# An adaLN block on eight cores: gates made in the middle, output weights scaled by the gate, part of the out-projection moved forward

## The chip, the cores and the metric

The kernel runs on the 8 cores of one Trainium2 chip. Each core owns four tiles of 128 tokens of one of the four batch entries (the two cores of an entry take alternate tiles) and works without exchange with the others. The metric is the device time of the slowest core in microseconds (us). Below, PE is TensorE, DVE VectorE, ACT ScalarE, POOL GpSimd and SP the engine that issues the DMAs.

## What is computed

```python
x = L0_attn_x                                        # (4, 1024, 1024)
mod = (_silu(L0_c) @ L0_wmod).reshape(4, 6, 1, -1)
sa, ca, ga, sb, cb, gb = (mod[:, i] for i in range(6))
ga = (2 * (ga >= 0) - 1) * jnp.maximum(jnp.abs(ga), 0.25)   # gb alike
h = _layernorm(x) * (1 + ca) + sa
x = x + ga * attention(h)      # 16 heads of 64, causal softmax, ctx @ Wo.T + bo
h = _layernorm(x) * (1 + cb) + sb
x = x + gb * ffn(h)            # h @ W.T + b + top-2 of 8 LoRA experts
```

## The kernel before

Every matrix product is made at float32 accuracy out of three float32r products of rounded parts: hi by hi, hi by lo, lo by hi. So each weight and each activation is split: ACT copies a tile into its "hi" part, and DVE or POOL subtracts to get "lo".

Block one (`attention_phase`) has a first part (layernorm of all rows, the modulation's columns, the first projections) and then a loop over 8 pairs of heads, n = 0 to 7, each with slots j = 0 to 10. A unit u (one head, one query tile) has its scores in slot u, its transposes in slot u + 2 and its context product two or more slots later. Between these PE runs projections for this pair and the next (`PLAN`, `parts_of`, `project`, L533): five units of 24 matmuls per pair, numbered Q = 0, K = 1 and 2, V = 3 and 4, where 2 and 4 use the second half of the normalized rows `hT`. Each unit goes through one bank `psZ` (psX) and one copy `Zs` (`copy_z`, L742). All engines run in program order. On DVE a unit takes `row_max` (L877), `normalize` (L887) and `pt_lo` (L895); on ACT `exps` (L707) and `pt_hi` (L719). POOL splits weights (`split_w`, L445).

The modulation's late vectors (GA, CB, SB, GB) are summed on DVE from `wlate` (`late_sum`, L938), 4 slices per pair, and one vector is complete every two pairs. `late_columns` (L626) turns it into a column per partition with 8 float32 matmuls, which the trace shows as 16.

In pair 7 the out-projection starts. `Wo_in` lies where `hT` was, so SP waits for all projections before it loads it (L404, L408), ACT makes `Wo_hi` in slots 3 to 7 (`WO_PLAN`, L860) and POOL `Wo_lo` (L460). Of the eight half tiles of the out-projection, each 24 matmuls, three are made in block one (`OUT_PLAN`, `output_projection`, L647).

Block two (`feed_forward_phase`) starts when all engines have ended block one. PE makes the second half of tile 1, then the gate row of GA (`gate_rows`, L1218: a matmul of ones with a diagonal matrix, which DVE makes from the columns, L1393 to L1402), tile 2, the gate row of GB, tile 3 with the transposes of tile 0's norm between (L1205, L1227), and then four feed-forward tiles (L1244 and on). DVE adds the bias (L1415), multiplies by the gate (L1425), adds to x (L1428), takes statistics (L1431, L169 to L186), normalizes (L1448), splits three of eight feed-forward weights (L1137) and tile 0's h (L1522). POOL splits the other five and the LoRA weights (L1137, L1188), all after ACT's hi parts (L1350). The first feed-forward tile waits for all weights and for tile 0's h.

Of the kernel before, what the change touches and what calls it, by code (L numbers as in the profile page):

```python
# [16 lines left out]
F32 = mybir.dt.float32  # L17
F32R = mybir.dt.float32r
# [28 lines left out]
COL = {SA: 0, CA: 1, SB: 2, CB: 3, GA: 4, GB: 5}  # L47
LATE = (GA, CB, SB, GB)
# [9 lines left out]
def unit_chunks(u):  # L58
# [17 lines left out]
FIRST_V = 16  # L76
# [13 lines left out]
WO_PLAN = {3: (0, 1), 4: (2, 3), 5: (4, 5), 6: (6,), 7: (7,)}  # L90
# [31 lines left out]

def planned(n, unit):

    pair = n if unit >= V0 else n + 1
    return None if pair == PAIRS or (pair == 0 and unit < FIRST_UNITS) else pair


def parts_of(n, slot):

    if n == PAIRS - 2 and slot == SLOTS - 1:
        return [(n + 1, V0, 0, ZMM)]
    if n in (0, PAIRS - 1) and slot < 3:

        first = FIRST_V if n else ZMM
        return [(n, V0 + 1, 0, first)] if slot == 0 else [(n, V0 + 1, first, ZMM)] if slot == 1 and n else []
# [52 lines left out]
def attention_phase(nc, x, c, wearly, wlate, wqkv, wo, w, lb, other_limit, mod_cols, identf, ones, ctxT, Wo, wo_at, ahead,  # L189
                    banks):  # L190
# [4 lines left out]
    with ExitStack() as ctx:  # L195
# [3 lines left out]
        def sem(name):  # L199
# [41 lines left out]
        Zs = sb("Zs", [P, HALF])  # L241
# [16 lines left out]
        def psum(name, shape):  # L258
# [10 lines left out]
        psO_first = ((psZ, psS[0]), (psS[1],))  # L269
# [24 lines left out]
            [sem("late_in0"), sem("late_in1")], sem("late_acc"), sem("late_cols"), sem("late_copied"))  # L294
# [1383 lines left out]
```

## Time and profile before

| | us |
|---|---|
| median of 3 runs (lowest, highest) | 576.42 (574.94, 576.93) |
| the profiled execution | 575.23 |
| its span on the slowest core | 573.4 |
| busy: PE, DVE, ACT, POOL | 510.0, 402.0, 270.9, 125.0 |

The profile shows one execution on the slowest of the eight cores, all times in us from the start of its span. A view named "timeline" lists start, duration, engine, line, operation, tiles written and read, and in brackets the idle time before it and who ended that. L numbers are lines of the kernel before.

### The profile page before, as it was taken

Reading aid. Unit: us, or ns where it says so; the run is one execution under the profiler, and the core shown is the slowest. Engines: PE = TensorE matmul, PEld = TensorE weight load, DVE = VectorE, ACT = ScalarE, POOL = GpSimd, SP = SyncE. Lnnn points to the kernel's source line nnn. Section 1 sums busy time; section 2 is a strip of 40 time slices with the busy share of each in tenths; the row PEclk is TensorE's granted clock in tenths of the full one; section 3 lists DMA queues with packets and bytes.
Section 4 is the critical chain, followed back from the end, with each engine's and each line's share of the span. In section 5 each row is a group of like instructions: output and inputs, shape, how many; then the busy total and the mean of one; then the engine's idle time right before and its main releaser. Section 6 shows DMA issues by size and latency. Waiting matters only on the chain. (4 is left out here: it accounts for less than half of the span.)

```text
span 573.4 us, 7443 instructions; the slowest of 8 cores (564.9 to 573.4 us)
## 1 busy us (share of the span) xinstructions
PE 510.0 (89%) x2712; PEld 427.1 (74%) x2712; DVE 402.0 (70%) x722; ACT 270.9 (47%) x503; POOL 125.0 (22%) x67
## 2 busy tenths in 40 slices
PE   0477789999999999999999999999887959699995
PEld 0365667878888888878888888888665837499995
DVE  3999557756855965974884784675486189878854
ACT  1556645645554654753664573545393144122320
POOL 1034631111110301201111111100079056100220
PEclk9979897999999999999999999999977988899999
DMA  7995043501512332242241150230297070110011
GB/s 210 336 347 170 1 143 123 171 13 66 170 52 73 116 107 73 88 133 75 75 147 63 53 179 1 75 109 2 77 290 276 1 239 1 38 38 1 38 39 71
DMA packets 16292, 61.34 MB, mean 107 GB/s; under 512 B 2304, under 2 KB 2688, under 8 KB 15232
## 3 DMA queue, kind: packets, MB, share of 16 engines
q1 hardware_dynamic: 16256, 60.87, 32.8%
q8 instruction: 22, 0.36, 0.3%
q14 instruction: 14, 0.11, 0.1%
HBM read 54.57 MB, written 2.10 MB: 99 GB/s over the span
## 5 line engine op out<-in xcount | busy, mean ns | idle before, releaser
L545 PE MATMUL psX<-hT_hi,W_hi 128*128 128x512 f32 x280 | 114.9, 410 | 0.7 <-ACT Zs L742 0.7
L545 PE MATMUL psX<-hT_lo,W_hi 128*128 128x512 f32 x280 | 110.6, 395 | 0.0
L545 PE MATMUL psX<-hT_hi,W_lo 128*128 128x512 f32 x280 | 110.3, 394 | 0.0
L445 POOL TENSOR_TENSOR W_lo<-W_in,W_hi 128x1024 fp32r<-128x1024 f32 x21 | 50.1, 2387 | 251.2 <-ACT W_hi L780 251.2
L719 ACT ACTIVATE PT_hi<-psT 128x512 fp32r<-128x512 f32 (+1 forms) x96 | 47.1, 526 | 52.3 <-PE psT L510 51.9
L895 DVE TENSOR_TENSOR PT_lo<-psT,PT_hi 128x512 fp32r<-128x512 f32 (+1 forms) x96 | 54.1, 590 | 12.0 <-ACT PT_hi L719 12.0
L545 PEld LDWEIGHTS psX<-hT_hi,W_lo 128*128 128x128 f32 x280 | 53.0, 189 | 11.2
L545 PEld LDWEIGHTS psX<-hT_hi,W_hi 128*128 128x128 f32 x280 | 53.2, 190 | 9.9 <-ACT Zs L742 1.1
L510 PE MATMUL psT<-identf,Pb 128*128 128x128 f32 x320 | 49.6, 285 | 12.3 <-DVE Pb L887 10.1
L887 DVE TENSOR_SCALAR Pb<-Pb,rinv 128x256 f32<-128x256 f32 (+1 forms) x64 | 59.8, 934 | 0.3
L545 PEld LDWEIGHTS psX<-hT_lo,W_hi 128*128 128x128 f32 x280 | 53.3, 190 | 8.9
L510 PEld LDWEIGHTS psT<-identf,Pb 128*128 128x128 f32 x320 | 37.4, 146 | 20.5 <-DVE Pb L887 13.6
L742 ACT ACTIVATE Zs<-psX 128x512 f32<-128x512 f32 x35 | 20.9, 598 | 63.6 <-PE psX L545 63.6
L529 PE MATMUL psPV<-PT_hi,Vs 128*128 128x256 f32 x192 | 48.2, 287 | 0.3 <-DVE Vs L922 0.3
L877 DVE TENSOR_REDUCE negmax<-psA 128x1 f32<-128x256 f32 (+1 forms) x32 | 22.0, 688 | 35.0 <-PE psA L495 34.5
L530 PE MATMUL psPV<-PT_lo,Vs 128*128 128x256 f32 x192 | 45.9, 285 | 0.0
L877 DVE TENSOR_REDUCE negmax<-psB 128x1 f32<-128x512 f32 (+1 forms) x32 | 30.4, 949 | 21.6 <-PE psB L495 21.5
L938 DVE SCALAR_TENSOR_TENSOR mod_acc<-late_w,c_silu,mod_acc 128x1024 f32<-128x1024 f32 x28 | 38.6, 1378 | 2.1 <-DMA late_w<-in_wlate 2.0
L529 PEld LDWEIGHTS psPV<-PT_hi,Vs 128*128 128x128 f32 x192 | 37.5, 195 | 1.9 <-DVE PT_lo L895 1.3
L530 PEld LDWEIGHTS psPV<-PT_lo,Vs 128*128 128x128 f32 x192 | 37.8, 197 | 0.0
L707 ACT ACTIVATE Pb<-psB,negmax 128x512 f32<-128x512 f32 (+1 forms) x32 | 28.9, 904 | 16.5 <-DVE negmax L877 16.5
L707 ACT ACTIVATE Pb<-psA,negmax 128x256 f32<-128x256 f32 (+1 forms) x32 | 22.1, 692 | 26.3 <-DVE negmax L877 26.3
(264 smaller groups left out, 1036.4 us busy)
## 6 DMA issues: line engine op xcount, KB each, us to landing
late_w<-in_wlate SPq DMA_DIRECT2D x32, 512.0 KB, 4.8
W_in<-in_wqkv SPq DMA_DIRECT2D x23, 512.0 KB, 4.4
early_w<-in_wearly SPq DMA_DIRECT2D x16, 512.0 KB, 17.7
Ww_in<-in_w SPq DMA_DIRECT2D x4, 1160.0 KB, 16.6
xn<-in_x SPq DMA_DIRECT2D x8, 512.0 KB, 14.8
Qx<-Qs SPq DMA_DIRECT2D x16, 256.0 KB, 3.5
Wo_in<-in_wo SPq DMA_DIRECT2D x4, 1024.0 KB, 12.3
xt<-in_x SPq DMA_DIRECT2D x4, 512.0 KB, 10.6
```

The source lines that it names most:

```text
L445: pool.tensor_tensor(out=W[1][:, part, :, :], in0=W_in[:, n % 2, :, :], in1=W[0][:, part, :, :].bitcast(F32), op=ALU.subtract).then_inc(w_ ...
L510: last = pe.transpose(psT[i % 2][:, t * P:(t + 1) * P], Pb[:, u % 2, (k0 + t) * P:(k0 + t + 1) * P], identf[:, :])
L529: pe.matmul(psPV[:, q], v, hi[:, k, q], start=k == 0, stop=False)
L530: last = pe.matmul(psPV[:, q], v, lo[:, k, q], start=False, stop=k == tiles - 1)
L545: last = pe.matmul(out, weight, moving, start=i == 0, stop=i == ZMM - 1)
L707: act.activation(Pb[:, u % 2, 0:width], psS[u % 2][:, 0:width], ACT.Exp, bias=negmax[:, u:u + 1], accum_out=rowsum[:, u:u + 1]).then_inc(e ...
L719: act.activation(hi[:, k0:k0 + nk, q:q + P], psT[i % 2][:, 0:nk * P].rearrange("p (k q) -> p k q", q=P), ACT.Copy).then_inc(pthi_done, 1)
L742: act.activation(Zs[:, :], psZ[:, :] if pair else first_bank[unit], ACT.Copy).then_inc(zs_done, 1)
L877: dve.tensor_reduce(negmax[:, u:u + 1], psS[u % 2][:, 0:key_tiles(u) * P], AX.X, ALU.max, negate=True).then_inc(max_done, 1)
L887: dve.tensor_scalar(Pb[:, u % 2, 0:width], Pb[:, u % 2, 0:width], rinv[:, u:u + 1], None, ALU.mult).then_inc(norm_done, 1)
L895: dve.tensor_tensor(lo[:, k0:k0 + nk, q:q + P], psT[i % 2][:, 0:nk * P].rearrange("p (k q) -> p k q", q=P), hi[:, k0:k0 + nk, q:q + P].bit ...
L938: ins = dve.scalar_tensor_tensor(out=acc[:, :], in0=late_w[:, i % 2, :], scalar=c_silu[:, k:k + 1], in1=acc[:, :], op0=ALU.mult, op1=ALU.add)
```

## The change

The two gates are now the first two late vectors. At the end of pairs 1 and 3 ACT and DVE split the sum itself into hi and lo rows, and in pairs 2 and 4 two float32r products of ones with each half row broadcast and sum it in `psPV` (`gate_row`), ACT copies it out doubled, and DVE forms the gate in three steps in slots 7 to 9. The gate chain and the fp32 gate rows of block two are gone.

The last pair's projections are made in the order K1, V1, Q, K0, V0. V1 goes to a second copy, `Zv`. The second half of `hT`, now stored by halves, is thus free in pair 6, and the 4 MB of `Wo_in` are loaded there, first half before and second half behind the swap of Q. POOL multiplies `Wo_in` by the gate (8 instructions) before the splits. The bias is scaled by the gate once. All of tiles 0 and 1 (four half tiles) is projected in block one: hi parts of pairs 0 to 6 in slots 3 to 7, each added by DVE into x in SBUF (`add_part`), which holds x plus the scaled bias (`add_bias`); the rest in slots 8 to 10 and behind. ACT makes `Wo_hi` in slots 2 to 4 of pair 7 and the context's hi parts in slots 1 and 2; POOL also makes the context's lo parts of tiles 2 and 3 there. In block two DVE adds the bank to x, no gate is multiplied, POOL adds the bias to tiles 2 and 3 before its weight splits, and the loads of these x tiles come first on SP. The first feed-forward tile waits for `po_free` at its start.

```diff
+COL = {SA: 0, CA: 1, SB: 2, CB: 3}
+LATE = (GA, GB, CB, SB)
+ROWS = 2
...
-WO_PLAN = {3: (0, 1), 4: (2, 3), 5: (4, 5), 6: (6,), 7: (7,)}
+WO_PLAN = {2: (0, 1), 3: (2, 3, 4), 4: (5, 6, 7)}
...
+OUT_PLAN = {3: ((0, DONE[0:3]),), 4: ((0, DONE[3:7]),), 5: ((1, DONE),), 6: ((2, DONE),), 7: ((3, DONE),)}
+REST_PLAN = {8: (0,), 9: (1,), 10: (2, 3)}
...
+CONTEXT_SLOTS = {1: (0, 1), 2: (2, 3), 9: (4,), 10: (5,)}
+GATE_SUM_SLOTS = (7, 8, 9)
...
+LAST_ORDER = (2, 4, 0, 1, 3)
+LAST_NEXT = {3: (2, 12), 4: (2, 12), 5: (4, 24), 6: (0, 12), 7: (0, 12), 8: (1, 12), 9: (1, 12)}
+LAST_OWN = {0: 12, 1: 6, 2: 6}
...
+        hT = [[nc.alloc_sbuf_tensor_at(f"hT_{n}{half}", [P, KT, HALF], F32R, offset=wo_at + (2 * half + i) * H_BYTES)
+               for half in range(2)] for i, n in enumerate(("hi", "lo"))]
...
+                load_late(n, LATE_SLOTS[2])
+                if n + 2 < PAIRS:
+                    load_w(n + 2, 1)
+                load_late(n, LATE_SLOTS[3])
+                if n == PAIRS - 3:
+                    sp.wait_ge(gates_ready, ROWS)
+                    sp.dma_start(bo_b[:, :], bo.broadcast_to([P, E])).then_inc(bo_in, 16)
+                    sp.dma_start(LB_in[:, :], lb).then_inc(lb_in, 16)
+                if n == PAIRS - 2:
+                    sp.wait_ge(z_done, z_count(n + 1, V0 + 1))
+                    load_wo(0)
+                    load_wo(2)
+                swap_q(n + 1)
...
+            sp.wait_ge(z_done, z_count(PAIRS - 1, 1))
+            load_tile(0)
+            load_late(PAIRS - 1, LATE_SLOTS[2])
+            sp.wait_ge(z_done, z_count(PAIRS - 1, V0))
+            load_tile(1)
             sp.wait_ge(w_ready, 3 * PAIRS)
             sp.wait_ge(scores_done, val(PAIRS - 1, UNITS, 0))
...
+            pool.wait_ge(gates_ready, 1)
+            for k in range(KT):
+                pool.wait_ge(wo_in[k // 2], 16)
+                pool.tensor_tensor(out=Wo_in[:, k, :], in0=Wo_in[:, k, :], in1=ga[:, :], op=ALU.mult
+                                   ).then_inc(wo_scaled, 1)
             for t in range(2):
                 split_context_lo(pool, t, clo_done)
             for k in range(KT):
                 pool.wait_ge(wo_hi, k + 1)
                 pool.tensor_tensor(out=Wo_lo[:, k, :], in0=Wo_in[:, k, :], in1=Wo_hi[:, k, :].bitcast(F32),
                                    op=ALU.subtract).then_inc(wo_lo, 1)
+            for t in range(2, OWN):
+                split_context_lo(pool, t, clo_done)
             pool.wait_ge(wo_lo, KT)
+            pool.wait_ge(clo_done, OWN)
             def projection_operands(unit, k, product):
                 which, half = UNIT_OF[unit]
                 a, b = ((0, 0), (0, 1), (1, 0))[product]
...
+            def gate_row(v, half):
+                pe.wait_ge(ones_ready, 1)
+                pe.wait_ge(rowhi_done, v + 1)
+                pe.wait_ge(rowlo_done, v + 1)
+                pair = (v + 1) * STEPS_PER_VECTOR
+                if half == 0:
+                    pe.wait_ge(ctx_done, val(pair, GROUPS, 0))
+                else:
+                    pe.wait_ge(vlo_done, val(pair, 2, 1))
+                c = slice(half * HALF, (half + 1) * HALF)
+                pe.matmul(psPV[:, :], ones_r[:, :], row_hi[:, c], start=True, stop=False)
+                pe.matmul(psPV[:, :], ones_r[:, :], row_lo[:, c], start=False, stop=True).then_inc(rows_done, 1)
...
+            def first_part(i, pairs):
+                t, half = FIRST_PARTS[i]
+                if 0 in pairs:
+                    if i:
+                        pe.wait_ge(part_added, i)
+                    else:
+                        pe.wait_ge(zs_done, zs_count(PAIRS - 1, V0))
+                    pe.wait_ge(clo_done, t + 1)
                 for k in pairs:
...
+                        last = projection_step(psZ[:, :], t, half, k, product, k == 0 and product == HI_HI,
+                                               k == DONE[-1] and product == LO_HI)
+                if DONE[-1] in pairs:
+                    last.then_inc(part_done, 1)
+            def rest_start(i):
+                t, half = FIRST_PARTS[i]
+                if i == 0:
+                    pe.wait_ge(part_added, len(FIRST_PARTS))
+                else:
+                    pe.wait_ge(exp_done, val(PAIRS - 1, UNITS, UNITS - 1 + t))
+                for k in DONE:
+                    pe.wait_ge(wo_lo, k + 1)
+                    projection_step(psO[t][half], t, half, k, HI_LO, k == 0, False)
+            def rest_end(t):
+                k = PAIRS - 1
+                pe.wait_ge(clo_last, 1)
+                pe.wait_ge(wo_lo, KT)
+                for half in range(2):
+                    for product in (HI_HI, HI_LO, LO_HI):
+                        last = projection_step(psO[t][half], t, half, k, product, False, product == LO_HI)
+                last.then_inc(o_done, 1)
...
+            def row_high(v):
+                act.wait_ge(late_acc, (v + 1) * KT)
+                if v:
+                    act.wait_ge(gates_ready, v)
+                act.activation(row_hi[:, :], acc[:, :], ACT.Copy).then_inc(rowhi_done, 1)
+            def row_copy(v, half):
+                act.wait_ge(rows_done, 2 * v + half + 1)
+                act.activation((ga, gb)[v][:, half * HALF:(half + 1) * HALF], psPV[:, :], ACT.Copy, scale=2.0
+                               ).then_inc(row_out, 1)
...
                         for k in WO_PLAN.get(j, ()):
...
+                            if k == 0:
+                                act.wait_ge(z_done, ZUNITS * PAIRS)
+                            act.wait_ge(wo_scaled, k + 1)
                             act.activation(Wo_hi[:, k, :], Wo_in[:, k, :], ACT.Copy).then_inc(wo_hi, 1)
...
+                        for i in CONTEXT_SLOTS.get(j, ()):
+                            context_hi(i)
...
+            def gate_step(v, i):
+                g = (ga, gb)[v]
+                if i == 0:
+                    dve.wait_ge(row_out, 2 * v + 2)
+                    ins = dve.tensor_scalar(row_tmp[:, :], g[:, :], 0.0, 0.5, ALU.is_ge, ALU.subtract)
+                elif i == 1:
+                    ins = dve.scalar_tensor_tensor(out=g[:, :], in0=g[:, :], scalar=-1.0, in1=g[:, :], op0=ALU.mult,
+                                                   op1=ALU.max)
+                else:
+                    dve.wait_ge(gate_chain, 2 * v + 2)
+                    ins = dve.scalar_tensor_tensor(out=g[:, :], in0=g[:, :], scalar=0.5, in1=row_tmp[:, :], op0=ALU.max,
+                                                   op1=ALU.mult)
+                ins.then_inc(gates_ready if i == 2 else gate_chain, 1)
...
+            def scale_bias():
+                dve.wait_ge(bo_in, 16)
+                dve.wait_ge(gates_ready, 1)
+                dve.tensor_tensor(bo_b[:, :], bo_b[:, :], ga[:, :], ALU.mult).then_inc(bo_scaled, 1)
+            def add_bias(t):
+                dve.wait_ge(x_in[t], 16)
+                dve.wait_ge(bo_scaled, 1)
+                dve.tensor_tensor(xt[t][:, :], xt[t][:, :], bo_b[:, :], ALU.add).then_inc(x_biased, 1)
+            def add_part(i):
+                t, half = FIRST_PARTS[i]
+                c = slice(half * HALF, (half + 1) * HALF)
+                dve.wait_ge(part_done, i + 1)
+                dve.wait_ge(x_biased, t + 1)
...
+                            add_bias(j - 2)
+                        for i, pairs in OUT_PLAN.get(j, ()):
+                            if DONE[-1] in pairs:
+                                add_part(i)
+                        if j == SLOTS - 2:
+                            split_context_lo(dve, OWN, clo_last)
+                            late_copy(len(LATE) - 1)
+            split_context_lo(dve, OWN + 1, clo_last)
...
+            load_x(2)
+            load_x(3)
...
+            add_bias(2)
+            add_bias(3)
...
+                    pe.wait_ge(po_free, t + 3)
+                else:
...
+            def projection(t):
+                dve.wait_ge(o_done, t + 1)
+                if t >= 2:
+                    dve.wait_ge(x_biased, t - 1)
+                x1 = xt[t][:, :]
                 for half in range(2):
                     c = slice(half * HALF, (half + 1) * HALF)
-                    last = dve.tensor_tensor(residual_place(t)[:, c], psO(t)[half], bo_b[:, c], ALU.add)
+                    last = dve.tensor_tensor(x1[:, c], x1[:, c], psO[t][half], ALU.add)
...
+            projection(0)
+            statistics(0)
+            normalize(0)
...
+            projection(1)
             statistics(1)
             normalize(1)
             for k in ON_DVE[2:]:
                 weight_lo(dve, k)
             norm_lo(0)
-            residual(2)
+            projection(2)
+            projection(3)
             dve.wait_ge(rows_in, 32)
```

## Rows read from the trace of the kernel before

**Rows 1.** Busy time by stage (windows; PE, PEld, DVE, ACT, POOL, then granted clock).
```profile
403.36:459.85 56.49, 47.94 (x240) 39.42 (x240) 30.78 (x48) 24.86 (x46) 25.84 (x10) 0.88 0.50 163
460.05:507.12 47.07, 36.26 (x137) 27.05 (x138) 42.21 (x76) 17.93 (x24) 18.36 (x8) 0.89 0.27 85
507.12:573.40 66.28, 60.07 (x353) 58.80 (x351) 46.60 (x132) 13.59 (x35) 7.18 (x3) 0.99 0.11 40
```
**Rows 2.** PE's waits from 403 to 508 us (total, times, longest).
```profile
PE psT L510 <- DVE Pb L887: 7.6, 3, 4.2
PE psG L1218 <- DVE xn L1402: 6.1, 1, 6.1
PE psB L1205 <- DVE ob L1415: 4.7, 1, 4.7
```
**Rows 3.** Timeline of DVE, start of block two.
```profile
464.81 2.52 DVE L1395 TENSOR_TENSOR g_abs<-g_abs,mod_cols 128x16 f32<-128x16 f32 x1
...
481.51 2.54 DVE L172 TENSOR_TENSOR dm<-dm 128x4 f32<-128x4 f32 x1
484.09 2.62 DVE L173 SCALAR_TENSOR_TENSOR dm<-dm,st 128x4 f32<-128x4 f32 x1
...
490.14 0.81 DVE L1448 TENSOR_SCALAR xn<-xt,mean,rstd 128x1024 f32<-128x1024 f32 x1
...
493.46 1.22 DVE L1425 TENSOR_TENSOR ob<-ob,ga 128x1024 f32<-128x1024 f32 x1
...
497.76 0.15 DVE L172 TENSOR_TENSOR dm<-dm 128x4 f32<-128x4 f32 x1
```
**Rows 4.** Timeline of POOL, last pair and block two.
```profile
422.73 21.71 POOL L460 TENSOR_TENSOR Wo_lo<-Wo_in,Wo_hi 128x1024 fp32r<-128x1024 f32 x8
...
478.49 8.19 POOL L1137 TENSOR_TENSOR Ww_lo<-Ww_in,Ww_hi 128x1160 fp32r<-128x1160 f32 x3 [8.61 <-ACT Ww_hi L1350]
486.65 2.35 POOL L1188 TENSOR_TENSOR LB_lo<-LB_in,LB_hi 128x1024 fp32r<-128x1024 f32 x1
```
**Rows 5.** Busy time of L887 alone, DVE, in pair 6 and in pair 7 (windows).
```profile
376.00:392.00 16.00, 2.16 (x4) 1.00 0.32 98
408.00:441.00 33.00, 7.74 (x8) 0.82 0.85 278
```
**Rows 6.** The same of L938, the late sums.
```profile
374.00:384.00 10.00, 2.54 (x2) 1.00 0.26 62
408.00:441.00 33.00, 7.64 (x4) 0.82 0.85 278
```
**Rows 7.** Timeline of DVE, pair 7.
```profile
431.20 3.27 DVE L938 SCALAR_TENSOR_TENSOR mod_acc<-late_w,c_silu,mod_acc 128x1024 f32<-128x1024 f32 x1 [1.98 <-DMA late_w<-in_wlate]
...
437.79 2.07 DVE L887 TENSOR_SCALAR Pb<-Pb,rinv 128x1024 f32<-128x1024 f32 x1
```
**Rows 8.** Granted clock behind PE's wait for the gate (windows, columns as in group 1).
```profile
470.00:475.00 5.00, 3.12 (x5) 1.50 (x5) 4.93 (x16) 0.60 (x1) 0.00 (x0) 0.50 0.56 238
```
**Rows 9.** Late columns of GA, timeline of PE.
```profile
171.55 1.84 PE L626 MATMUL psPV<-ones,mod_acc 128*128 128x1 f32 x16
```
**Rows 10.** Timeline of PE, pair 7 and block two.
```profile
407.12 0.28 PE L492 MATMUL psA<-Ks,Qs 128*128 128x256 f32 x1
...
460.64 0.39 PE L1205 MATMUL psB<-Wo_hi,c_lo 128*128 128x512 f32 x1
460.87 0.39 PE L1205 MATMUL psB<-Wo_hi,c_hi 128*128 128x512 f32 x1
...
471.88 3.78 PE L1218 MATMUL psG<-xn,ones 128*128 128x512 f32 x4 [6.08 <-DVE xn L1402]
...
487.02 1.88 PE L1218 MATMUL psG<-gb,ones 128*128 128x512 f32 x4
```
**Rows 11.** The last K unit before pair 7: its copy on ACT and its lo part on DVE (timelines).
```profile
395.36 0.60 ACT L742 ACTIVATE Zs<-psX 128x512 f32<-128x512 f32 x1 [1.20 <-PE psX L545]
...
398.26 1.40 DVE L916 TENSOR_TENSOR Ks<-Zs,Ks 64x512 fp32r<-64x512 f32 x2 [0.24 <-ACT Ks L753]
```
**Rows 12.** ACT by form, 405 to 442 us (busy, mean ns, idle before).
```profile
L860 ACT ACTIVATE Wo_hi<-Wo_in 128x1024 fp32r<-128x1024 f32 x8 | 8.2, 1059 | 0.6 <-DMA Wo_in<-in_wo 0.6
```
**Rows 13.** DMA issues of 455 to 480 us (KB each, median us to landing).
```profile
Ww_in<-in_w SPq DMA_DIRECT2D x2, 1160.0 KB, 10.4
bo_b<-in_bo SPq DMA_DIRECT2D x1, 512.0 KB, 5.8
```

More of the change, by code:

```diff
@@ L120, with order_of, qk_place_of, v_half @@
 FIRST_Z = {unit: i + 1 for i, unit in enumerate((*HALF_UNITS[0], *HALF_UNITS[1], 4))}
+LAST_ORDER = (2, 4, 0, 1, 3)
+LAST_NEXT = {3: (2, 12), 4: (2, 12), 5: (4, 24), 6: (0, 12), 7: (0, 12), 8: (1, 12), 9: (1, 12)}
+LAST_OWN = {0: 12, 1: 6, 2: 6}
+def order_of(pair):
+    return LAST_ORDER if pair == PAIRS - 1 else range(ZUNITS)
+def qk_place_of(pair, unit):
+    return [u for u in order_of(pair) if u < QK].index(unit)
+def v_half(pair, i):
+    return 1 - i if pair == PAIRS - 1 else i
 def planned(n, unit):
@@ L129, in parts_of @@
 def parts_of(n, slot):
[L131 to L136, printed above, removed]
+    if n == PAIRS - 2 and slot in LAST_NEXT:
+        unit, count = LAST_NEXT[slot]
+        done = sum(c for t, (u, c) in LAST_NEXT.items() if u == unit and t < slot)
+        return [(n + 1, unit, done, done + count)]
+    if n == PAIRS - 1:
+        done = sum(c for t, c in LAST_OWN.items() if t < slot)
+        return [(n, V0, done, done + LAST_OWN[slot])] if slot in LAST_OWN else []
+    if n == 0 and slot < 3:
+        return [(n, V0 + 1, 0, ZMM)] if slot == 0 else []
+    if n == PAIRS - 2 and slot > 2:
+        return []
     return [(planned(n, unit), unit, sum(counts[:slot - first]), sum(counts[:slot - first + 1]))
@@ L547, in project, with v_transposes @@
                     last.then_inc(z_done, 1)
-            def v_transposes(pair, half):
-                pe.wait_ge(zs_done, zs_count(pair, V0 + half))
+            def v_transposes(pair, i):
+                unit = V0 + v_half(pair, i)
+                pe.wait_ge(zs_done, zs_count(pair, unit))
                 if pair:
@@ L1194, in _, with output_projection @@
         def _(pe):
[L1195 to L1199 removed]
+            def output_projection(t, ks):
+                if t == OWN - 1 and 0 in ks:
+                    pe.wait_ge(po_free, 1)
                 for k in ks:
[L1201 removed]
+                    hi = c_hi[:, t, k, :]
                     operands = ((hi, Wo_hi), (hi, Wo_lo), (c_lo[:, t, k, :], Wo_hi))
                     for product, (tokens, weight) in enumerate(operands):
[L1204 to L1205 removed]
+                        for half in range(2):
+                            last = pe.matmul(psO[t][half], tokens, weight[:, k, half * HALF:(half + 1) * HALF],
                                              start=k == 0 and product == 0, stop=k == KT - 1 and product == 2)
@@ L1208, in output_projection @@
                     last.then_inc(o_done, 1)
-            def gate_rows(i):
-                pe.wait_ge(diag_done, (i + 1) * KT)
-                if i:
-                    pe.wait_ge(ga_ready, 2)
-                diag = (xn2, gb)[i]
-                for half in range(2):
-                    pe.matmul(psG[half][:, :], ones[:, :], diag[:, half * HALF:(half + 1) * HALF], start=True, stop=True
-                              ).then_inc(grow_done, 1)
             def norm_transposes(t, half):
```

378 lines of the change are left out of this document (153 added, 225 removed).

## The prediction

> **What bounds the kernel now.** I read the execution (575.23 us, span 573.4) by stage first. The feed-forward tiles keep PE at a granted clock of 0.99; in the two stages ahead of them it is 0.88 and 0.89, and PE has gaps [rows 1]. From the last V unit at 403.4 to the first feed-forward matmul at 507.1 PE takes 103.8 us. An out-projection matmul starts every 0.227 us [rows 10], so all 192 are 43.6 us; V projections, scores, transposes, contexts and late columns are some 25. The view of waits then names what PE stands for there: normalized scores (7.6 us), the gate's diagonal (6.1) and a bias add (4.7) [rows 2]. All three are DVE's, and DVE is busy 42.2 of 47.1 us in block two [rows 1].
>
> Why DVE is late is in its timeline: steps on 16 or 4 elements take 2.5 to 2.6 us, where the same step takes 0.15 later [rows 3], and they end when a POOL instruction ends (3 in 8.19 us, [rows 4]). In pair 7 the same is milder. Eight normalizations take 7.74 us, where a pair's clean time is 2 x 2.16; four late sums take 7.64 instead of 2 x 2.54 [rows 5, 6]. Together 6.0 us are lost, in the seven of these twelve steps that meet a busy POOL: 0.85 each. Steps that read PSUM don't show it. PE's gaps cost twice: behind the gate's wait the granted clock is 0.50, the lower level [rows 8].
>
> **Pairs 1 to 6.** Two late columns of 1.84 us [rows 9] become 8 matmuls of 0.227, so 3.7 becomes 1.8. Against it V's transposes wait for one more ACT copy (0.6 us, [rows 11]) behind the Z copy, once per gate; the second half's copy has slot 2's work as cover. Gate steps, row splits and the bias scaling lie in DVE's idle time. A gain of 1.9, a loss of 1.2: I take 0, bounds -2 and +2. Eight scalings on POOL start in pair 6, beside projections that cover what they hold up.
>
> **The order of the last pair.** Ahead of pair 7's first scores stand 156 projection matmuls of pairs 6 and 7 instead of 160, and a wait of 0.7 us between two V units goes: they start at 407.1 - 0.9 - 0.7 = 405.5 [rows 10]. The last K unit now ends in slot 9, and only a context product (1.9) and 12 matmuls (2.7), 4.6 us, lie between it and the scores; from copy to the end of lo it takes 4.3 (395.36 to 399.66, [rows 11]). No slack is left: price 0 to 1, I take 0. SP is moved too: the swap of Q queues behind the wait for V1, and half of the weights behind the swap. I estimate the halves in SBUF near 390 and 408, and all scaled at 416. ACT's 8 x 1.06 us of hi parts [rows 12] and four context copies now stand in slots 1 to 4, ahead of the exponentials of the slots that follow; that holds PE in slots 3 and 4, beside DVE, for 0 to 4 us.
>
> **Pair 7 on DVE.** Before, from the first scores (407.4) to the end of the last normalization (437.79 + 2.07 = 439.9, [rows 7]) 32.5 us. Added: two bias adds of 1.22 (the form of L1425, [rows 3]) and four adds of half that form from PSUM, 0.68: 5.2. Removed: the wait of 2.0 for a late slice behind the weights [rows 7]. POOL is busy from about 405 on, not from 421, so all fourteen steps in SBUF (8 normalizations, 4 late sums, 2 bias adds) are exposed: 14 x 0.85 = 11.9, 5.9 more. Sum: 32.5 + 5.2 - 2.0 + 5.9 = 41.6, from 405.8 to 447.4. Behind it PE has transposes 1.0, late columns 1.8, a context 1.9 and 7 + 14 + 12 matmuls of 0.227: 12.2. With 1.4 for the low clock behind waits, block one ends at 461, against 459.9, with 24 matmuls more in it. Bounds 455 and 467.
>
> **Block two.** PE's own work is 96 matmuls and some transposes, 23 us. ACT's hi parts no longer stand behind a gate row, only behind the loads: a 512 KB row landed 5.8 us after issue, the last weights 10.4 after theirs [rows 13], 14 after the block's start. One 512 KB load more stands ahead, so hi parts end near +19, tile 0's affine steps, hi and lo behind them, and this chain alone gives a feed-forward start at +27, the lower bound.
>
> I take a later value, since DVE and POOL collide. POOL has two bias adds of 2.4, five splits of 2.7 and one of 2.35 [rows 4], 20.7 us from +6 on, when x is there, nearly without gap. DVE has: add and statistics of tile 0 (5.9 clean), norm 0.8, two splits of 1.36, add and statistics of tile 1 (5.7), norm 0.8, a split 1.36, tile 0's lo 1.23 and the add of tile 2 (1.3) for which `po_free` now makes the feed-forward wait. After the first norm each step of two SBUF operands costs the rest of a POOL instruction. Step by step: the splits end after POOL's second and third instruction (+13, +17), tile 1's add is free of it until +19.8, three or four tiny steps wait out POOL's last four (+30.2), and 6.0 us follow: +36.2. Bounds 27 and 38. I take 36, as rows 3 show this for these very lines. So 47.1 becomes 36: the gate chain, the gate rows (3.8 and 1.9, [rows 10]), 24 matmuls and a multiply per tile go.
>
> The four feed-forward tiles keep their 66.3 us [rows 1]. PE stands idle some 10 us ahead of them and starts at the lower clock, as in rows 8: 4 us at half rate, price 2.
>
> **Sum.** 461 + 0.2 (change of block) + 36 + 66.3 + 2 = 565.5 of span, 7.9 under 573.4; beside the profiled 575.23 that is 567.3. The median of the runs lies 1.2 above that execution: 568.5, and I give 568.
>
> The Trainium skill (SBUF — State Buffer, "SBUF: two separate sides") says that VectorE and GpSimd share a port pair as an exclusive lock, held for the whole instruction, and that the loser fully blocks, also where VectorE has two SBUF inputs. By that rule the trace agrees in block two (2.5 us for 4 elements); for pair 7 it speaks against this change, and the second rival is what it gives.
>
> **Rivals.**
> 1. A milder collision in block two: DVE slips its statistics through POOL's gaps. Block two 28 to 31, block one 458: time 558 to 562. For: tile 0's statistics run before x lands. Against: rows 3.
> 2. Each exposed step of pair 7 loses half a POOL instruction of 2.7, at random arrival: 14 x 1.35 = 18.9, 7.0 more: 575, no change within 0.3%.
> 3. Slower: in pair 7 each exposed step loses a whole POOL instruction, as DVE comes back just when POOL has taken its turn [rows 3]: 14 x 2.7 = 37.8, 26 more than the 11.9, of which PE's and ACT's work beside it absorbs some 9: 585. It decides from 0.85 + 8/14 = 1.4 us per step on. For: POOL is without a gap from 405 to 449. Against: the 0.85 beside a gapless POOL.
> 4. DVE's work fits under PE's 14-matmul parts: block one ends at 452, block two at +27: 550 to 555.
>
> **How the numbers follow.** Forecast (562 to 573) 0.47, rival 1 0.23, rival 2 0.08, rival 3 0.11, rival 4 0.11. A measurement tells 0.3% (1.7 us) from nothing. Faster 0.81, same 0.08, slower 0.11. The range takes in the forecast, rivals 1 and 2 and the bounds: 555 to 577.
>
> **What would show it.** Right: no wait for a gate; block one's last matmul near 461; pair 7's exposed steps 0.85 longer than clean; steps on 4 elements of 2.5 us in block two, and a first feed-forward matmul 36 us after its start, released by DVE. Wrong: ACT's hi copies or SP's weights holding up PE in slots 3 and 4, scores that wait for the last K unit, or a feed-forward start before +31.

## The result and the profile after

| us | before | after |
|---|---|---|
| median of 8 runs each (lowest) | 575.79 (574.63) | 579.1 (576.61) |
| ratio, 95% interval | | 1.0051 [1.0031, 1.0071] |
| the profiled execution, its span | 575.23, 573.4 | 579.07, 577.3 |

The change makes the kernel 0.5% slower. The forecast was 568, with a range that ended at 577. Some executions of every kernel, before's too, run at a lower granted clock and take 6 us and more longer: so e1_clo_first and e5_bias_late have no ratio below, and since 7 of the 11 executions of before behind the ratios of e2 to e4, and 4 of the 6 behind those of e6, e7 and b1, are such (580 to 582 us, against 573 to 576), these ratios overstate the gain, and the medians beside them are of executions in which every core was granted 0.95 or more.

Cores differ by up to 9 us within one execution, so stages are read on all eight and averaged. The marks are the first score matmul of pair 7, the first out-projection matmul of block two, the first feed-forward matmul and the end.

| mean of 8 cores, us | scores of pair 7 | block two | feed-forward | end | block one's last part | block two's length | feed-forward's |
|---|---|---|---|---|---|---|---|
| before | 404.4 | 456.3 | 503.3 | 569.6 | 52.0 | 47.0 | 66.3 |
| after | 406.6 | 467.2 | 503.8 | 572.0 | 60.6 | 36.6 | 68.2 |

So the change does what it is for in block two (10.4 less), and block one gives all of it back. The stage windows of the kernel after, which answer to [rows 1]; columns as there:
```profile
408.10:470.95 62.85, 47.44 (x253) 38.73 (x252) 39.19 (x55) 27.03 (x49) 43.17 (x16) 0.86 0.32 110
470.95:508.60 37.65, 24.93 (x105) 20.08 (x105) 36.42 (x50) 13.84 (x18) 20.72 (x9) 0.85 0.29 105
508.60:577.30 68.70, 62.64 (x352) 61.57 (x352) 40.22 (x128) 13.56 (x35) 7.17 (x3) 0.95 0.08 31
```
POOL, 25.84 of 56.5 us in that stretch before, is now busy for 43.17 of 62.85. The view of PE's waits from 403 to 512 us, against [rows 2]:
```profile
PE psX L712 <- POOL c_lo L353: 13.1, 1, 13.1
PE psH L1391 <- DVE xn L1559: 8.7, 1, 8.7
PE psG L1408 <- DVE xt L1542: 3.9, 1, 3.9
```
The three waits of before are gone. In their place stands one of 13.1 us that the forecast's sum has no term for (its list of signs of being wrong names SP's weights holding up PE in slots 3 and 4), and it is not on DVE: the first out-projection step waits for the lo part of a context tile, which POOL makes. Seven of the eight cores show it, with 10.1 to 13.1 us, and the eighth has a gap of 10.1 in the same place. Two timelines of this execution (core 3) say why. SP's queue:
```profile
384.30 0.80 SPq L438 DMA_DIRECT2D Wo_in<-in_wo  x2
401.53 0.47 SPq L411 DMA_DIRECT2D Qx<-Qs  x1
...
402.66 1.61 SPq L403 DMA_DIRECT2D late_w<-in_wlate  x2
404.31 1.24 SPq L438 DMA_DIRECT2D Wo_in<-in_wo  x2
405.60 0.47 SPq L441 DMA_DIRECT2D xt<-in_x  x1
```
and POOL's:
```profile
389.92 11.03 POOL L512 TENSOR_TENSOR Wo_in<-Wo_in,ga 128x1024 f32<-128x1024 f32 x4 [14.39 <-DMA Wo_in<-in_wo]
414.88 11.51 POOL L512 TENSOR_TENSOR Wo_in<-Wo_in,ga 128x1024 f32<-128x1024 f32 x4 [13.93 <-DMA Wo_in<-in_wo]
426.34 5.11 POOL L353 TENSOR_TENSOR c_lo<-ctxT,c_hi 128x896 fp32r<-128x896 f32 x2
431.42 22.07 POOL L518 TENSOR_TENSOR Wo_lo<-Wo_in,Wo_hi 128x1024 fp32r<-128x1024 f32 x8
```
The second half of the weights is issued at 404.3, behind the swap of Q and two late slices, and lands at 414.9. POOL stands idle for 13.9 us in front of it, scales four rows until 426.3, and only then comes to the two context splits, whose hi parts ACT had finished at 414.0. Half a queue stood behind a load that its head needed and its tail did not.

### The profile page after: what moved, and what is told of

It reads as the page before. It is cut to its first block and busy times, and to the rows that moved or that the text cites. A ratio compares the mean times of both kernels' runs of the same rounds, so it can differ in the third digit from the quotient of the medians.

```text
span 577.3 us, 7399 instructions; the slowest of 8 cores (568.7 to 577.3 us)
## 1 busy us (share of the span) xinstructions
PE 502.9 (87%) x2680; PEld 423.0 (73%) x2680; DVE 411.5 (71%) x706; ACT 272.7 (47%) x507; POOL 155.7 (27%) x78
## 5 line engine op out<-in xcount | busy, mean ns | idle before, releaser
L498 POOL TENSOR_TENSOR W_lo<-W_in,W_hi 128x1024 fp32r<-128x1024 f32 x21 | 50.1, 2387 | 253.5 <-ACT W_hi L901 253.5
L1016 DVE TENSOR_SCALAR Pb<-Pb,rinv 128x256 f32<-128x256 f32 (+1 forms) x64 | 61.7, 964 | 0.3
L571 PE MATMUL psT<-identf,Pb 128*128 128x128 f32 x320 | 47.5, 278 | 6.1 <-DVE PT_lo L1024 3.5
L1006 DVE TENSOR_REDUCE negmax<-psA 128x1 f32<-128x256 f32 (+1 forms) x32 | 22.1, 690 | 36.6 <-PE psA L556 36.1
L851 ACT ACTIVATE Zs<-psX 128x512 f32<-128x512 f32 x34 | 20.4, 599 | 56.9 <-PE psX L606 56.9
L1480 ACT ACTIVATE h2n<-psH,mod_cols 128x128 f32<-128x128 f32 x32 | 12.0, 456 | 48.6 <-PE psH L1391 48.6
## 6 DMA issues: line engine op xcount, KB each, us to landing
xn<-in_x SPq DMA_DIRECT2D x8, 512.0 KB, 13.9
```

The lines of the kernel that those rows point to most:

```text
L498: pool.tensor_tensor(out=W[1][:, part, :, :], in0=W_in[:, n % 2, :, :], in1=W[0][:, part, :, :].bitcast(F32), op=ALU.subtract).then_inc(w_ ...
L571: last = pe.transpose(psT[i % 2][:, t * P:(t + 1) * P], Pb[:, u % 2, (k0 + t) * P:(k0 + t + 1) * P], identf[:, :])
L851: act.activation(z_copy(pair, unit)[:, :], psZ[:, :] if pair else first_bank[unit], ACT.Copy).then_inc(zs_done, 1)
L1006: dve.tensor_reduce(negmax[:, u:u + 1], psS[u % 2][:, 0:key_tiles(u) * P], AX.X, ALU.max, negate=True).then_inc(max_done, 1)
L1016: dve.tensor_scalar(Pb[:, u % 2, 0:width], Pb[:, u % 2, 0:width], rinv[:, u:u + 1], None, ALU.mult).then_inc(norm_done, 1)
```

## The experiments

All stage times are means of eight cores, as above. Each ratio is to the kernel before on the same chip, and the median of that kernel there stands in brackets. Timelines below are of core 3, views of waits of the slowest core, unless said otherwise. The stretch ahead of pair 0's scores, which none of these edits touches, takes 78.3 to 79.7 us in these executions (after: 79.7), so differences of 1 us in the scores of pair 7 and in the end say nothing.

| run | profiled, us | ratio, 95% | median (before) | scores of pair 7 | block one's last part | block two | end |
|---|---|---|---|---|---|---|---|
| after | 579.07 | 1.0051 [1.0031, 1.0071] | 579.1 (575.2) | 406.6 | 60.6 | 36.6 | 572.0 |
| e1_clo_first | 575.97 | none | 576.0 (574.4) | 405.9 | 58.9 | 35.6 | 568.7 |
| e2_wo_early | 573.27 | 0.9997 [0.9943, 1.0051] | 575.5 (574.4) | 408.7 | 56.2 | 35.7 | 568.8 |
| e3_pool_after_norm | 573.02 | 0.9932 [0.9881, 0.9984] | 573.9 (574.4) | 405.1 | 60.4 | 34.5 | 568.2 |
| e4_both (e2 and e3) | 573.95 | 0.9909 [0.9857, 0.9962] | 572.8 (574.4) | 409.6 | 56.3 | 34.5 | 568.4 |
| e7_bias_only (e4 and later bias adds) | 574.00 | 0.9911 [0.9859, 0.9964] | 573.8 (574.1) | 408.6 | 57.9 | 34.5 | 568.8 |
| e5_bias_late (e7 and order of hi parts) | 573.38 | none | 573.4 (574.1) | 407.9 | 54.6 | 34.6 | 565.0 |
| e8_block_one_only | 575.31 | 0.9982 [0.9967, 0.9998] | 572.8 (574.3) | 405.8 | 56.9 | 36.4 | 567.2 |
| e6_clo_first_bias_late | 567.56 | 0.9827 [0.9689, 0.9965] | 567.7 (574.1) | 403.3 | 56.3 | 34.5 | 562.2 |
| e10_splits_on_dve (e6 and splits) | 567.38 | 0.9873 [0.9858, 0.9888] | 567.1 (574.3) | 403.7 | 56.8 | 32.1 | 560.5 |
| e9_no_scaling (e6 less the scaling) | 562.81 | 0.9813 [0.9796, 0.9831] | 563.2 (574.3) | 402.2 | 54.1 | 34.5 | 559.1 |
| b1_before_pool_after_norm | 572.50 | 0.9877 [0.9738, 1.0015] | 572.5 (574.1) | 404.7 | 51.1 | 41.9 | 566.6 |

### The wait for POOL: its order or its load

e1_clo_first moves the two context splits ahead of the second half's scalings:
```diff
             for k in range(KT):
+                if k == 4:
+                    for t in range(2):
+                        split_context_lo(pool, t, clo_done)
                 pool.wait_ge(wo_in[k // 2], 16)
...
-            for t in range(2):
-                split_context_lo(pool, t, clo_done)
```


> The changed kernel with POOL's two context lo parts (tiles 0 and 1) moved ahead of the scalings of weight tiles 4 to 7. Theory A: PE's 13.1 us wait in slot 3 of pair 7 is POOL's program order: the context parts, ready at 414, stand behind four scalings that wait for a late load. Then the parts are done near 418, PE's wait for them falls to 1 to 3 us, but ACT's hi parts of tiles 5 to 7 come after scalings that now end near 431, and PE waits for these in slot 4: 3 to 6 us. Block one ends 3 to 8 us earlier than in the changed kernel, time 571 to 576. Theory B (the port: DVE's steps beside POOL's own set the pace of pair 7, as forecast): the wait only moves on to DVE's normalizations, and the time stays within 2 us of 579.

e2_wo_early issues all four loads of the weights together, ahead of the swap of Q:
```diff
                 if n == PAIRS - 2:
                     sp.wait_ge(z_done, z_count(n + 1, V0 + 1))
-                    load_wo(0)
-                    load_wo(2)
+                    for k in range(0, KT, 2):
+                        load_wo(k)
...
-            load_wo(4)
-            load_wo(6)
```


> The changed kernel with all four loads of the output weights issued behind the last V1 unit, ahead of the swap of Q and the late slices. Theory A: all weights are in SBUF near 396, all scaled near 412, the context lo parts come at 415 and 417, PE's 13.1 us wait falls below 3 us and block one ends 8 to 11 us earlier, time 568 to 571. Theory B (port): fourteen exposed DVE steps still pay 0.85 us and more each, PE waits for DVE instead, block one ends at most 4 us earlier, time 575 to 579. If the loads rather hold up the swap or the late slices behind them, the first scores of pair 7 start later than in the changed kernel, which its trace shows.

Both remove the wait for POOL, and in both another takes its place in the same slot. PE's waits in e1_clo_first, then in e2_wo_early (403 to 512 us):
```profile
PE psX L713 <- ACT Wo_hi L990: 7.9, 3, 7.5
```
```profile
PE psX L710 <- ACT Wo_hi L987: 7.7, 2, 7.5
...
PE psA L551 <- DVE Ks L1043: 3.5, 1, 3.5
```
So of 13 us only 1.7 (e1) and 4.4 (e2) come off block one: behind the first chain a second was nearly as late, and in e1 two waits for DVE's `Pb` and `PT_lo`, of 1.5 and 1.2, come new. Theory A is right in both runs about who held PE and wrong about the price (3 to 8 and 8 to 11 were expected); e1's time is in its range of 571 to 576, e2's, 575.5, is not in its 568 to 571. The last line above is e2's price ahead of pair 7: pair 6 takes 55.2 us from scores to scores (after: 51.7), since POOL scales without a pause, meets DVE's two lo steps of pair 7's K (5.19 us instead of 1.41), and PE waits for these before it can make the first scores.

### POOL and DVE in block two

e3_pool_after_norm, and the same wait in the kernel before as b1_before_pool_after_norm (there behind `context_lo(pool, 3)`):
```diff
+            pool.wait_ge(xn_done, 1)
             add_bias(2)
             add_bias(3)
```


> The changed kernel with one wait more: in block two POOL starts its bias adds and weight splits only when DVE has normalized tile 0. Theory A (collision in block two, as forecast): the six scalar steps of tile 0's statistics take 0.2 us instead of 2.3 to 2.6, the norm ends about 7 us after the block's start instead of 22.6, PE's wait of 8.7 us for it goes, and POOL's work is 3 us later; the steps of tile 1 now pay some of it, so the first feed-forward matmul comes 2 to 6 us earlier than the 40.6 us of the changed kernel. Time 573 to 577. Rival: DVE only meets the same POOL instructions later, one for one; PE's wait ahead of the feed-forward grows by what the other loses, and the time stays at 578 to 580.

> The kernel before, with one wait more on POOL: its splits of the feed-forward weights in block two start only when tile 0's normalization is done. Theory (POOL's instructions hold back DVE's steps on a few elements in block two, in the kernel before as in the changed one): those steps fall from 2.5 to about 0.2 us, tile 0's norm comes 5 to 9 us earlier, POOL's work ends later and now sets the end of the splits, block two 47 becomes 41 to 44, time 570 to 573. Rival (block two is bound by the gate's chain and PE, and DVE's small steps wait for something else): block two stays at 46 to 48, time unchanged within 1.

DVE in block two of the kernel after, where POOL is busy from 475.16 on:
```profile
475.12 0.15 DVE L205 TENSOR_SCALAR rstd<-rtmp 128x1 int32<-128x1 int32 x1
475.31 2.26 DVE L208 SCALAR_TENSOR_TENSOR rtmp<-rstd,hvar 128x1 f32<-128x1 f32 x1
477.60 2.31 DVE L212 SCALAR_TENSOR_TENSOR rstd<-rtmp,rstd 128x1 f32<-128x1 f32 x1
479.95 2.62 DVE L208 SCALAR_TENSOR_TENSOR rtmp<-rstd,hvar 128x1 f32<-128x1 f32 x1
482.61 2.62 DVE L212 SCALAR_TENSOR_TENSOR rstd<-rtmp,rstd 128x1 f32<-128x1 f32 x1
485.26 2.57 DVE L208 SCALAR_TENSOR_TENSOR rtmp<-rstd,hvar 128x1 f32<-128x1 f32 x1
487.86 2.55 DVE L212 SCALAR_TENSOR_TENSOR rstd<-rtmp,rstd 128x1 f32<-128x1 f32 x1
490.44 3.08 DVE L1559 TENSOR_SCALAR xn<-xt,mean,rstd 128x1024 f32<-128x1024 f32 x1
```
and the same steps in e6_clo_first_bias_late, which has this wait too:
```profile
466.04 0.22 DVE L208 SCALAR_TENSOR_TENSOR rtmp<-rstd,hvar 128x1 f32<-128x1 f32 x1
466.29 0.16 DVE L212 SCALAR_TENSOR_TENSOR rstd<-rtmp,rstd 128x1 f32<-128x1 f32 x1
...
467.38 0.81 DVE L1561 TENSOR_SCALAR xn<-xt,mean,rstd 128x1024 f32<-128x1024 f32 x1
```
Seven steps that took 18.0 us take 2.0 when POOL holds still. In e3, whose only edit is this wait, tile 0's normalization also starts 5.7 us into the block, on all eight cores. That POOL is what holds these steps is thereby shown. The block gains only 2.1 us in the kernel after (36.6 to 34.5), though tile 0's normalization starts 5.7 us into the block in e6 and 19.5 in the kernel after: POOL's eight instructions now run beside tile 1's statistics, where e6's timeline has five steps of 1.8 to 2.6 us. In time e3 takes 573.9, as expected and 5 under the kernel after; it is not told from the kernel before (574.4). In the kernel before the same wait gives 5.1 (47.0 to 41.9, expected 41 to 44); tile 0's normalization comes 17.9 us into the block instead of 30.0, and steps on 16 and 4 elements ahead of it take 0.15 to 0.2, against [rows 3]. The time of b1, 572.5, is in the expected range too. The rival that took the gate's chain and PE for the bound of that block is out. Of the 5.1 the feed-forward stage takes back 2.6 (68.9 instead of 66.3), since PE now stands for 7.4 us ahead of it. The first 18.4 us of that stage, in b1 and in the kernel before (columns as in [rows 1]):
```profile
501.60:520.00 18.40, 18.40 (x94) 18.10 (x95) 13.23 (x42) 4.33 (x11) 0.00 (x0) 0.84 0.00 1
```
```profile
507.10:525.50 18.40, 18.40 (x109) 18.08 (x108) 14.56 (x42) 4.33 (x11) 0.00 (x0) 1.00 0.08 30
```

### Both together, and the second chain

> The two edits together: early loads of the output weights, and POOL behind tile 0's norm in block two. If the two stretches are independent, the gains add: 8 to 11 and 2 to 6 us under 579, so 562 to 569, which beats the kernel before (575.8). Rival (the collision only moves): 568 to 571, the gain of the loads alone.

In e4_both the stages add: block one's last part is 56.3, as in e2, and block two 34.5, as in e3. But pair 6 takes 55.3, as in e2, so the end comes no earlier than in either, and its time, 572.8, lies in neither expected range (562 to 569, and 568 to 571). What stays in block one is 7.5 us of PE in slot 3. Its timelines show the second chain over three engines. DVE:
```profile
420.08 2.80 DVE L1066 SCALAR_TENSOR_TENSOR mod_acc<-late_w,c_silu,mod_acc 128x1024 f32<-128x1024 f32 x1
422.81 3.36 DVE L1184 TENSOR_TENSOR xt<-xt,bo_b 128x1024 f32<-128x1024 f32 x1
...
426.16 1.20 DVE L1004 TENSOR_REDUCE negmax<-psB 128x1 f32<-128x1024 f32 x1
```
ACT:
```profile
427.39 1.11 ACT L813 ACTIVATE Pb<-psB,negmax 128x1024 f32<-128x1024 f32 x1 [3.48 <-DVE negmax L1004]
...
428.98 2.94 ACT L987 ACTIVATE Wo_hi<-Wo_in 128x1024 fp32r<-128x1024 f32 x3
```
The bias add stands ahead of the row maximum on DVE, that releases the exponentials on ACT, and the hi part of weight 2 stands behind these in ACT's queue. In the kernel after, the same bias add waited 3.74 us for its load of x besides.

e7_bias_only and e5_bias_late take this chain apart:
```diff
-                        if j in (2, 3):
-                            add_bias(j - 2)
+                        if j in (4, 5):
+                            add_bias(j - 4)
```
and, in e5_bias_late alone,
```diff
-WO_PLAN = {2: (0, 1), 3: (2, 3, 4), 4: (5, 6, 7)}
+WO_PLAN = {2: (0, 1, 2), 3: (3, 4), 4: (5, 6, 7)}
```


> As the run with early weights and POOL's hold, with one edit: the two bias adds of DVE go from slots 2 and 3 to slots 4 and 5; hi parts in slots 2, 3, 4 as two, three, three. Theory: the bias add was 3.4 us of the chain behind which PE waited 7.5, so the wait of slot 3 falls to about 4, block one to 53; what is left goes with the order of the hi parts, as the run beside it shows: time 569 to 571. Rival (the order of the hi parts is all of it): wait 7 or more, 573.

> The weights' four loads ahead of the swap of Q and POOL's hold until tile 0's norm stay as in the run that did both; new are the order of the last pair on DVE and ACT: the two bias adds go from slots 2 and 3 to slots 4 and 5, behind the normalizations there, and the hi parts are made three, two, three instead of two, three, three in slots 2, 3, 4. Theory (PE's 7.5 us in slot 3 are a chain over three engines: bias add behind a busy POOL, 3.4, ahead of row maximum 3, ahead of the exponentials, ahead of the hi part of weight 2): that wait falls under 2 us, block one goes from 56.3 to 49 to 52 us, all else stays, and the time is 566 to 570. Rival (ACT's own work, 8 hi parts and 4 context copies, is the load, in whatever order): a wait on ACT of 4 us or more comes back in slot 3, 4 or 5, block one stays over 54, time 571 or more.

Neither theory holds in full. With the bias adds moved, the wait on ACT falls from 7.5 to about 4, as expected, but a new one of 2.7 to 3.0 for the adds of the partial sums comes, since these now queue behind the bias adds, and block one gets 1.6 longer, not 3 shorter. With the order of hi parts the wait on ACT is gone, and block one is 3.3 shorter (57.9 to 54.6) but not 49 to 52. Of the two edits the order of ACT's copies is the one that pays in block one; no run makes it without the later bias adds, and in time it shows no gain that can be told (573.4 against 573.8). One core of the profiled run of e5_bias_late ends 3.6 us behind the next, so its time of 573.4 is worse than its mean end tells.

### The parts put together

e6_clo_first_bias_late joins the edits of e1, e3, e7 and e5 to the kernel after, and one more, ACT's copy of a gate row ahead of the Z copy of its slot (the texts count the two bias adds singly and call it the run with six edits):
```diff
+                    if j in (0, 2) and n and n % STEPS_PER_VECTOR == 0 and n // STEPS_PER_VECTOR <= ROWS:
+                        row_copy(n // STEPS_PER_VECTOR - 1, j // 2)
                     if n == 0 and j == 1:
                         copy_z(0, V0 + 1)
```


> The second half of the weights stays behind the swap of Q, as in the changed kernel, so pair 6 is free of the scalings of that half; POOL makes the lo parts of context tiles 0 and 1 ahead of the second half's scalings; POOL's hold until tile 0's norm and the later bias adds with the new order of hi parts as in the run beside it. Also the copy of a gate row goes ahead of the copy of Z in the same slot on ACT. Theory: pair 6 is back at 51.7 us (55.2 with all weights early), the scaled weights 4 to 7 come at about 425, as late as slot 4 needs them, block one 53 to 56; together the same as or up to 2 us under the run beside it: 566 to 570. Pairs 2 and 4 lose the 0.8 us wait for the copied gate row each: 46.9 instead of 47.7. Rival for the weights: the landing of the second half at 415 and four scalings of 2.8 hold slot 4 by 5 us or more: block one 58 or more, 571 or more. Rival for the rows: the wait lies on PE's own slot order, and pairs 2 and 4 stay at 47.7.

The theory holds but for block one, which is 56.3 (53 to 56 expected, 54.6 in e5): pair 6 takes 51.4 (55.2 in e2), pairs 2 and 4 take 46.9 instead of 47.7, and the time is 567.56. Against the run beside it (573.38) that is more than the 2 us that were expected at most; from the mean ends it is 2.8. The gate's row waits, 0.8 each in the kernel after,
```profile
PE psPV L625 <- ACT ga L891: 0.8, 1, 0.8
PE psPV L625 <- ACT gb L891: 0.8, 1, 0.8
```
are not in its view of waits. POOL no longer stands before the context splits:
```profile
411.47 4.34 POOL L353 TENSOR_TENSOR c_lo<-ctxT,c_hi 128x896 fp32r<-128x896 f32 x2 [12.90 <-ACT c_hi L881]
415.77 12.09 POOL L515 TENSOR_TENSOR Wo_in<-Wo_in,ga 128x1024 f32<-128x1024 f32 x4
```

> Of the run with six edits, the four that concern the last pair only, in the changed kernel: lo parts of context tiles 0 and 1 ahead of the second half's scalings on POOL, the two bias adds in slots 4 and 5, hi parts as three, two, three. Neither POOL's hold in block two nor the earlier copy of the gate rows. Theory (block one lost 13 us of PE's time to POOL's queue, and 7.5 more lay behind it in DVE's and ACT's queues; both are gone with these moves): block one 56 to 57 us instead of 60.6, block two as in the changed kernel, 36 to 37, pairs 2 and 4 at 47.7, and the time 569 to 572, faster than the kernel before. Rival (most of the gain of that run comes from POOL's hold and the rows): 574 or more, no faster than before.

e8_block_one_only shows that the moves of the last pair alone are enough to undo the loss: 0.9982 against 1.0051. Block one and block two are as expected; the time is not, with a median of 572.8 against 569 to 572 (lowest 571.75), though the mean end is 4.8 us earlier than in the kernel after: its cores are up to 9 us apart. The rest of the gain of e6 comes from POOL's wait (1.9), and from what lies ahead of pair 7's scores (2.5), of which the gate rows are 1.6.

### What the scaling itself costs

> Left out: the multiplication of the out-projection weights by the gate, all eight instructions of POOL; ACT's hi parts wait for the weights' loads instead. Else as the run with six edits. Theory (POOL's eight scalings, 22 us without a gap, cost DVE's steps with two SBUF operands about 0.65 each and one step of pair 6 3.2): the second unit's lo part of pair 6 takes 1.4 instead of 4.65 and pair 6 is 3 us shorter, 48 to 49; steps of pair 7 up to slot 3 are at their clean times; block one 51 to 54; time 560 to 564. Rival (the stalls there do not come from the scalings): the lo parts stay at 4.6, pair 6 at 51.4, block one at 56, time 566 or more.

The lo parts of pair 7's Q on DVE, two instructions, in windows of that line alone, are clean again:
```profile
380.00:400.00 20.00, 1.37 (x2) 1.00 0.57 195
```
where e6_clo_first_bias_late has, in its timeline,
```profile
394.47 4.65 DVE L1043 SCALAR_TENSOR_TENSOR Qs<-Zs,Qs 64x512 fp32r<-64x512 f32 x2
```
Pair 6 is 50.1 (51.4) and alike on all eight cores, block one 54.1 (56.3), the end 3.1 earlier. The time is as expected, and the two lo parts too; pair 6 (48 to 49 expected) and block one just miss. So does one part of the theory: steps of pair 7 up to slot 3 should have been clean. POOL comes to its context splits at 405.66 and to the splits of the weights at 409.97 here, and DVE's steps meet those, as a late sum at 408.3 shows, which takes 2.79 instead of 1.28. The scaling costs 3 to 5 us; DVE stays exposed as long as POOL has any such work.

### Less work for POOL in block two

```diff
-        ON_DVE = (0, 2, 4)
+        ON_DVE = (0, 1, 2, 3, 4, 6)
```


> As the run with six edits; in block two six of the eight splits of the feed-forward weights are made on DVE, where one takes 1.36 us, and two on POOL, where it takes 2.75; it was three and five. Theory (from tile 0's norm on, block two is as long as the sum of what DVE and POOL do on SBUF operands, since they exclude each other: 22.6 us of POOL and about 6 of DVE; three splits moved take 8.2 off and put 4.1 on): block two 34.5 becomes 28 to 31, tile 1's statistics are at 0.2 a step, the time 561 to 565. Rival (DVE's own queue is the bound, and three splits more lengthen it): block two 36 to 39, time 569 to 571.

Block two is 32.1 (34.5), where 28 to 31 was expected, and the time 567.15, where 561 to 565 was. The direction holds, the size doesn't, and two steps of tile 1's statistics still meet POOL, with 2.5 and 2.3 us. The end of DVE's timeline tells the rest:
```profile
486.53 0.81 DVE L1561 TENSOR_SCALAR xn<-xt,mean,rstd 128x1024 f32<-128x1024 f32 x1
487.26 5.19 DVE L1316 TENSOR_TENSOR Ww_lo<-Ww_in,Ww_hi 128x1160 fp32r<-128x1160 f32 x4
492.36 1.22 DVE L1633 TENSOR_TENSOR h_lo<-h2n,h_hi 128x1024 fp32r<-128x1024 f32 x1
```
POOL is done at 484.1, and four splits at their clean 1.3 follow on DVE alone: past that point it is the rival's bound, DVE's own queue. In time the two versions, 567.4 and 567.6 in the profiled executions, can't be told apart, and both are faster than both kernels.

## Why the prediction was wrong, point by point

What failed is the sum's account of POOL in the last pair: when the weights have landed and are scaled, and who waits for what stands behind them in POOL's queue. The forecast had a span of 565.5, the slowest core shows 577.3. On that core (3): scores 408.1 against 405.5 (+2.6), block one's last part 62.9 against 55.5 (+7.4), block two 37.6 with its change of block against 36.2 (+1.4), feed-forward 68.7 against 68.3 (+0.4).

- **Pairs 1 to 6, taken as 0.** Pairs 2 and 4, which make the gate rows, are each 1.0 longer than before (46.7 to 47.7): in total 2.0 against a bound of 2. The row copy behind the Z copy, named at 0.6 per gate, is a wait of 0.8, and the second half's copy is covered, as forecast. This wait and the row matmuls together are no longer than the late columns that they replace: from the first to the fifth unit's scores both kernels take 16 us. The 1.0 comes behind the last scores of these pairs (16.5 us up to the next pair's, instead of 15.4), where "gate steps lie in DVE's idle time" does not hold: the first stands on DVE ahead of a normalization, and PE waits there for 0.85 and 0.23 instead of 0.24. The kernel after, then before (core 7):
```profile
207.30 0.69 DVE L1167 TENSOR_SCALAR row_tmp<-ga 128x1024 f32<-128x1024 f32 x1
...
208.10 0.75 DVE L1016 TENSOR_SCALAR Pb<-Pb,rinv 128x1024 f32<-128x1024 f32 x1
...
209.60 1.06 PE L571 MATMUL psT<-identf,Pb 128*128 128x128 f32 x8 [0.85 <-DVE PT_lo L1024]
```
```profile
209.16 1.06 PE L510 MATMUL psT<-identf,Pb 128*128 128x128 f32 x8 [0.24 <-DVE PT_lo L895]
```
This is read from the timelines; no run moves the gate steps. e6 gains its 0.8 per pair from the other wait.
- **Order of the last pair, 1.6 less, with POOL's scalings in pair 6 covered by projections.** Pair 6 is 1.0 shorter, and two errors meet in this. Without the scalings it is 2.5 shorter (e9, 50.1 to 50.2 on every core against 52.7); with them it takes 50.7 to 54.4, and on four cores PE waits 1.2 to 1.9 us for DVE's lo part of a transposed tile, which meets them.
- **Weights in SBUF near 390 and 408, all scaled at 416.** This step failed. The first half came at 389.9, the second at 414.9, and all were scaled at 426.4. The issue at 404.3 and the 10.4 that [rows 13] have for large loads issued together give 414.7; from that issue to the forecast's 408 are under 4 us. And four scalings took 11.5, where the estimate left 8. Transfers from 400 to 432 us, by kind (KB each, median us from issue to landing), show the queue in which they stood:
```profile
Ww_in<-in_w SPq DMA_DIRECT2D x2, 1160.0 KB, 13.1
late_w<-in_wlate SPq DMA_DIRECT2D x4, 512.0 KB, 9.6
Wo_in<-in_wo SPq DMA_DIRECT2D x2, 1024.0 KB, 11.9
xt<-in_x SPq DMA_DIRECT2D x2, 512.0 KB, 11.9
```
- **PE in slots 3 and 4 held for 0 to 4 us by ACT's copies.** The place was right, the holder and the price were not: 13.1, and by POOL. The sum counted POOL's instructions as pressure on DVE only, and had no line for the two context splits that stand behind the eight scalings and release PE. PE came to them at 416.4. With all weights scaled at 416 the first split (2.6) would have ended at 418.6 and cost 2.2 us, so the missing line was hidden by the missing time: the landing was 6.9 late and the scalings 3.5 longer, and behind a queue without slack both pass to PE in full: 2.2 + 6.9 + 3.5 = 12.6 of the 13.1. The copies of ACT were a real second: 7.5 us once POOL was out of the way (e1, e2, e4), with a bias add on DVE at the head of that chain.
- **Fourteen exposed DVE steps at 0.85 each, 11.9.** Measured 9.0, 0.64 each, 2.9 less than the sum has: eight normalizations 8.69 instead of 4.32, four late sums 8.12 instead of 5.08, two bias adds 4.05 instead of 2.44. The rivals with 1.35 and 2.7 per step fall; the result has the sign of rival 3 and not its cause.
- **Block two 36, from DVE's collision with POOL.** Measured 36.6. The mechanism holds and e3, e6 and b1 show it by removing it. The order of events was different: x landed 4.2 us after the block's start, so six steps of tile 0's statistics collided, where the forecast had those of tile 1. That the length fits so well is in part luck.
- **Feed-forward 66.3 + 2.** Measured 68.2: right.

The Trainium skill (SBUF — State Buffer, "SBUF: two separate sides") has a DVE instruction with two SBUF inputs contend with a GpSimd instruction that reads SBUF for a shared port pair, which one of them holds for its whole instruction while the other blocks. The traces agree: `128x1` steps with two SBUF tensors take 2.3 to 2.6 us beside a busy POOL, `128x1` steps that read one stay at 0.15, and with POOL held back the former take 0.16 to 0.22. Larger steps that read one are not all spared: `xn` above took 3.08 instead of 0.81. In pair 7, for which the forecast took 1.35 per step to be what this rule gives, the steps lost 0.64.

## What to carry to other kernels

When work is put at the head of an in-order queue, list what stands behind it and who waits for that, with the time at which the head's input lands in the company it then has: here the two small splits at the tail cost PE 13 us. After one late chain is found, ask what is second; removing the first gave back 1.7 to 4.4 of 13 in that block, and three queues had to be put in order before the change paid. Where POOL and DVE both work out of SBUF, let a long chain of tiny DVE steps run while POOL waits.

## What I had not expected

- Holding POOL back by one wait shortens block two of the kernel before by 5.1 us, and its mean end by 3.0. The interval of its ratio reaches 1.0015, and its three executions (570.6 to 572.8) lie just under the two counted of the kernel before (573.2, 575.1), so this rests on the stage times.
- A copy that turns 8 integers per partition into floats, with one SBUF operand, took 2.33 us beside a busy POOL and 0.16 beside an idle one:
```profile
493.45 2.33 DVE L1638 CAST iota<-iota_i 128x8 f32<-128x8 int32 x1
```
```profile
468.11 0.16 DVE L1640 CAST iota<-iota_i 128x8 f32<-128x8 int32 x1
```
- A gain in the mean of the cores need not be one in the metric: in e5_bias_late one core ends 3.6 us behind all others (571.0 against 567.4), and the time is 573.4 for a mean end of 565.0.
